# Two transformer layers on one core: experts over routed tiles of 128 rows instead of over all rows

### What is the reference?

```python
x = L0_attn_x                                  # (8, 256, 128)
xn = _layernorm(x, axis=-1)
x = x + _L0_attn_ref(xn, ...) + _L0_ffn_ref(xn, ...)   # 16 query heads, 4 key heads of size 8; 8 experts
xn = _layernorm(x, axis=-1)
x = x + _L1_attn_ref(xn, ...) + _L1_ffn_ref(xn, ...)   # 16 heads with RoPE; FP4-quantized MLP, width 352

def _L0_ffn_ref(x, gate_w, gate_up_w, down_w):         # E = 8 experts, F = 256, TOP_K = 2
    router_probs = jax.nn.softmax(x_flat @ gate_w, axis=-1)
    top_k_probs, top_k_idx = jax.lax.top_k(router_probs, TOP_K)
    top_k_probs = top_k_probs / jnp.sum(top_k_probs, axis=-1, keepdims=True)
    gate_up = jnp.einsum('nd,edh->enh', x_flat, gate_up_w)
    hidden = jax.nn.silu(gate_up[..., :F]) * gate_up[..., F:]
    expert_out = jnp.einsum('enf,efd->end', hidden, down_w)
    sel = jnp.take_along_axis(jnp.transpose(expert_out, (1, 0, 2)), top_k_idx[:, :, None], axis=1)
    return jnp.sum(sel * top_k_probs[:, :, None], axis=1)
```

### What was edited?

The loop over rows is unrolled to one long list of steps over 16 row-layers, 0 to 7 for layer 0 and 8 to 15 for layer 1, and layer 0 of all rows goes ahead of layer 1. Routing is done for all 2048 tokens at once: 2 of 8 experts each make 4096 routed rows, and "pick" and "cnt" compute each one's place in a list sorted by expert, in which every expert begins at a multiple of 128, so that 39 tiles hold any distribution. "sc" scatters the normalized rows (high and low float16 parts) to DRAM by 32 indirect DMAs, "ld" loads them as tiles, and each tile goes through "te" (transpose), "up" (gate and up projection, with the expert's weights addressed by a register), "ht" (transpose of the product) and "dn" (down projection); "sy" stores three tiles at a time to DRAM. "gy" gathers both results of each token by 32 indirect DMAs, and "cb" weighs and adds them. Silu is written with Tanh. Normalizing and the last product of the quantization move from VectorE to GpSimd, the queues and the q/k/V tiles get a second buffer for even and odd rows, and the PSUM bank of the expert accumulator becomes a third "side" bank. The core of the diff (indented lines are within loops over ORDER, one on each engine):

```diff
+TT = ROWS * QT
+TOPK = 2
+TILES = TT * TOPK + E - 1
+LOADS = [(0, 3), (3, 15), (15, 27), (27, 39)]
+YG = 3
...
+    ("s", 1, 15), ("split", 0, 0), ("st", 0, 6), ("split", 0, 1), ("m", 1, 0), ("rt", 6, 0), ("split", 0, 2),
...
+    ("st", 3, 10), ("st", 3, 11), ("wo", 0, 0), ("st", 3, 12), ("fp4w", 0, 2), ("pv", 3, 1), ("sc", 6, 0),
+    ("sc", 7, 0), ("ld", 0, 0), ("te", 0, 0), ("te", 1, 0), ("s", 4, 0), ("at", 1, 0), ("s", 4, 1), ("up", 0, 0),
+    ("te", 2, 0), ("qk", 6, 0), ("st", 3, 13), ("s", 4, 2), ("ht", 0, 0), ("up", 1, 0), ("up", 2, 0), ("s", 4, 3),
...
+    ("s", 6, 15), ("ot", 4, 0), ("sy", 12, 0), ("s", 7, 0), ("s", 7, 1), ("s", 7, 2), ("s", 7, 3), ("s", 7, 4),
...
+    ("s", 7, 12), ("gy", 0, 0), ("fp4t", 0, 0), ("sm", 6, 0), ("gy", 1, 0), ("cb", 0, 0), ("gy", 2, 0), ("s", 7, 13),
+    ("s", 7, 14), ("s", 7, 15), ("st", 6, 0), ("st", 6, 1), ("ln", 8, 0), ("st", 6, 2), ("la", 8, 0), ("xq", 8, 0),
...
-    "side": {"fg": 2, "moe": 1, "m": 1, "xt": 1, "rt": 1, "qk": 1, "pt": 1, "v": 1, "ot": 1,
...
-BANKS = {"side": 2, "ring": 4, "group": 4}
...
+BANKS = {"side": 3, "ring": 4, "group": 4}
...
+                elif name == "ld":
+                    if j == 0:
+                        sp.wait_ge(scattered, 16 * TT * TOPK)
+                        sp.wait_ge(wgu_split, 4)
+                    lo, hi = LOADS[j]
+                    sp.dma_start(xst_t[:, lo:hi, :], xs_d[lo * P:hi * P, :].rearrange("(t p) d -> p t d", p=P)
+                                 ).then_inc(xs_in[j], 16)
...
+                    pe.wait_ge(both_set, 1)
...
+                elif name == "te":
+                    if j in [lo for lo, _ in LOADS]:
+                        pe.wait_ge(xs_in[ld_of(j)], 16)
+                    bank, full = claim(unit("side", step))
+                    for c in range(2):
+                        last = pe.transpose(bank[:].bitcast(F16)[:, c * P:(c + 1) * P],
+                                            xst_t[:, j, c * D:(c + 1) * D], ident16[:])
...
+                    expert[j] = pe.value_load(tile_e[0:1, j:j + 1], min_val=0, max_val=E - 1)
+                    evacuated(("te", j, 0), step)
+                    bank, full = claim(unit("side", step))
+                    cols_up = bass.ds(expert[j] * (2 * FF), 2 * FF)
+                    pe.matmul(bank[:], xe[p][:, 0, :], wgu16[:, 0, cols_up], start=True, stop=False)
+                    pe.matmul(bank[:], xe[p][:, 1, :], wgu16[:, 0, cols_up], start=False, stop=False)
+                    pe.matmul(bank[:], xe[p][:, 0, :], wgu16[:, 1, cols_up], start=False, stop=True).then_inc(full, 1)
...
+                elif name == "ht":
+                    evacuated(("up", j, 0), step)
+                    bank, full = claim(unit("side", step))
+                    for c in range(FC):
+                        last = pe.transpose(bank[:, c * P:(c + 1) * P], hid[p][:, c * P:(c + 1) * P], ident[:])
+                    last.then_inc(full, 1)
...
+                elif name == "dn":
+                    evacuated(("ht", j, 0), step)
+                    bank, full = claim(unit("side", step))
+                    for c in range(FC):
+                        last = pe.matmul(bank[:, 0:D], hT[p][:, c, :], wdn[:, bass.ds(expert[j] * (FC * D) + c * D, D)],
+                                         start=(c == 0), stop=(c == FC - 1))
+                    last.then_inc(full, 1)
...
+                    act.activation(xe[p][:].rearrange("p c n -> p (c n)"), bank[:].bitcast(F16)[:, 0:2 * P],
+                                   ACT.Copy).then_inc(rd, 1)
...
+                    act.activation(th[p][:], bank[:, 0:FF], ACT.Tanh, scale=0.5 / W_UP).then_inc(th_set, 1)
...
+                    act.activation(hT[p][:].rearrange("p c n -> p (c n)"), bank[:, 0:FF], ACT.Copy).then_inc(rd, 1)
...
+                    act.activation(ysb[g % 2][:, j % YG, :], bank[:, 0:D], ACT.Copy).then_inc(rd, 1)
...
+                elif name == "sc":
+                    if j == 0:
+                        pool.wait_ge(slot_set, 1)
+                        pool.wait_ge(xs_zeroed, 16)
+                    pool.wait_ge(xhl_set, j + 1)
+                    for t in range(QT * j, QT * j + QT):
+                        for k in range(TOPK):
+                            pool.indirect_dma_start(xs_d, bass.IndirectOffsetOnAxis(slot[:, k * TT + t:k * TT + t + 1], 0),
+                                                    xhl[:, t, :, :].rearrange("p c d -> p (c d)"), None
...
+                elif name == "gy":
+                    if j == 0:
+                        for c in range(2):
+                            pool.wait_ge(y_stored[c], 16 * len(range(c, TILES // YG, 2)))
+                    if j >= 2:
+                        pool.wait_ge(x1_set, j - 1)
+                    for q in range(QT):
+                        for k in range(TOPK):
+                            at = k * TT + QT * j + q
+                            pool.indirect_dma_start(ygat[p][:, q, k, :], None, y_d,
+                                                    bass.IndirectOffsetOnAxis(slot[:, at:at + 1], 0)
...
+                elif name == "cb":
+                    rows = slice(QT * j, QT * j + QT)
+                    pool.wait_ge(y_in[p], 64 * (j // 2 + 1))
+                    if j == 0:
+                        pool.wait_ge(share_set, 1)
+                    y4 = ygat[p][:].rearrange("p q k d -> p (q k) d")
+                    s4 = share[:, rows, :].rearrange("p q k -> p (q k)")
+                    link(pool.tensor_tensor(y4, y4, s4[:, :, None].broadcast_to([P, QT * TOPK, D]), ALU.mult))
+                    link(pool.tensor_tensor(ysum[:], ygat[p][:, :, 0, :], ygat[p][:, :, 1, :], ALU.add))
+                    h, v = unit("side", ("wo", j, 0))
+                    pool.wait_ge(side_read[h], v)
+                    pool.tensor_tensor(x[:, rows, :], x[:, rows, :], ysum[:], ALU.add).then_inc(x1_set, 1)
...
+                    link(dve.scalar_tensor_tensor(th[p][:], th[p][:], 1.0, bank[:, 0:FF], ALU.add, ALU.mult))
...
+                    dve.tensor_tensor(hid[p][:], th[p][:], bank[:, FF:2 * FF], ALU.mult).then_inc(rd, 1)
```

More of the change, by code:

```diff
@@ L62 @@
 PRED = float(np.float32(1.0) - np.float32(2.0 ** -24))
+ROUND = 1.5 * 2.0 ** 23
 ORDER = [
[14 rows of a table removed]
[L94 to L102, removed]
-]
@@ L106 @@
[L106 to L121, removed]
@@ L124 @@
[L124 to L137, removed]
@@ L139 @@
[L139 to L155, removed]
[152 rows of a table added]
+]
@@ L160, with layer, ld_of @@
+def layer(j):
+    return j // ROWS
+def ld_of(t):
+    return next(c for c, (lo, hi) in enumerate(LOADS) if lo <= t < hi)
 UNITS = {
-    "side": {"fg": 2, "moe": 1, "m": 1, "xt": 1, "rt": 1, "qk": 1, "pt": 1, "v": 1, "ot": 1,
-             "at": 1, "hqt": 1, "q": 1, "xqt": 1, "fp4t": 1, "fin": 1},
+    "side": {"xt": 1, "rt": 1, "cnt": 1, "te": 1, "up": 1, "ht": 1, "dn": 1, "v": 1, "qk": 1, "q": 1,
+             "m": 1, "ot": 1, "at": 1, "wo": 1, "xqt": 1, "fg": 2, "hqt": 1, "fin": 1, "fp4t": 1},
@@ L213, in sections @@
[L213 to L232, removed]
@@ new lines, in uses, with unit, latest @@
+def uses():
+    at = {}
+    for kind, takes in UNITS.items():
+        n = 0
+        for step in ORDER:
+            if step[0] in takes:
+                at[kind, step] = n
+                n += takes[step[0]]
+    return at
+AT = uses()
+def unit(kind, step, n=0):
+    k = AT[kind, step] + n
+    return k % BANKS[kind], k // BANKS[kind] + 1
+def latest(kind, steps, own=None):
+    last = {}
+    for k, step in sorted((AT[kind, step], step) for step in steps):
+        last[k % BANKS[kind]] = unit(kind, step)
+    if own is not None:
+        last.pop(unit(kind, own)[0], None)
+    return list(last.values())
@@ L309, in two_layers @@
         wdT = sb("wdT", [P, 3, D])
[L310 removed]
+        half = sb("half", [P, TT])
         unused = sb("unused", [P, 4])
[L314 to L319 removed]
@@ new lines, in two_layers @@
+        xst = sb("xst", [P, TILES * 2 * D], F16)
+        wgu = xst[:, 0:2 * E * 2 * FF].bitcast(F32)
+        xst_t = xst[:].rearrange("p (t d) -> p t d", d=2 * D)
+        x = sb("x", [P, TT, D])
+        stats = sb("stats", [P, 2 * TT, 6])
+        mv = sb("mv", [P, 2 * TT, 2])
+        veps, rstd = sb("veps", [P, 2 * TT]), sb("rstd", [P, 2 * TT])
+        xn = [sb(f"xn{n}", [P, QT, D]) for n in range(2)]
+        turned = sb("turned", [P, ROWS * TOK])
+        xnT = [turned[:].rearrange("p (b t) -> p b t", b=ROWS), sb("xnT1", [P, 2, TOK])]
@@ new lines, in two_layers @@
+        tile_i, tile_no = sb("tile_i", [P, TILES], I32), sb("tile_no", [P, TILES])
+        lower = sb("lower", [P, E, E])
+        count = sb("count", [P, TT + 1, E])
+        need, begin, ends = sb("need", [P, E]), sb("begin", [P, E]), sb("ends", [P, E])
+        part = sb("part", [P, E, E])
+        place = sb("place", [P, TT, E])
+        slot_f = sb("slot_f", [P, TOPK, TT])
+        slot = sb("slot", [P, TOPK * TT], U32)
+        tile_f = sb("tile_f", [P, TILES])
```

(164 more changed lines are left out.)

1233 lines of the change are left out of this document (579 added, 654 removed), and 159 rows, old and new, of the table ORDER.

### What does the profiler show before the change?

One profiled execution on the slowest core, in us unless ns is written; L12 is line 12 of the kernel. 1 busy time (PEld: TensorE's weight loads), 2 busy tenths in 40 slices (PEclk: granted clock), 3 DMA queues, 4 the chain that ended last, 5 costly groups with the idle time before them and its releaser, 6 DMA issues.

```text
span 540.3 us, 12238 instructions
## 1 busy us (share of the span) xinstructions
PE 459.5 (85%) x3969; PEld 331.6 (61%) x3969; DVE 393.6 (73%) x1013; ACT 292.9 (54%) x634; POOL 176.1 (33%) x253
## 2 busy tenths in 40 slices
PE   0367787989999899988998999999999999988646
PEld 0246655865588557865687568855785578745234
DVE  1877827987688968895798778886789589843560
ACT  1421275347942885367735794388536863677053
POOL 0624403640364106520453036411651054203000
PEclk9998998999999999999999999999999999999768
DMA  8051003200420023001310032003200130000100
GB/s 257 24 183 41 2 20 110 71 3 4 130 69 4 11 60 121 18 10 48 104 47 12 21 109 69 12 1 110 87 2 11 53 116 27 12 4 16 55 3 11
DMA packets 30773, 27.94 MB, mean 52 GB/s; under 512 B 5272, under 2 KB 28024, under 8 KB 29720
## 3 DMA queue, kind: packets, MB, share of 16 engines
q1 hardware_dynamic: 29032, 24.36, 14.7%
q10 hardware_dynamic: 1712, 3.21, 1.8%
HBM read 21.04 MB, written 6.66 MB: 51 GB/s over the span
## 4 chain that ended last, share of the span: by engine, by line
PE 41%; DVE 27%; ACT 11%; issue 10%; DMA 5%; SPq 3%; POOL 2%; DVEq 0%; ACTq 0%; POOLq 0%
DVE nm L1117 11%; ACT ex L847 7%; PE pvb L597 6%; PE ring L567 5%; PE acc L691 5%; PE ring L578 4%; PE side L678 4%; PE side L680 4%; PE side L679 3%; PE side L698 3%; DVE hu L1130 2%; DMA wv<-in_wv_dram 2%; PE side L557 1%; DVE fam L966 1%; DVE fv L973 1%
## 5 line engine op out<-in xcount | busy, mean ns | idle before, releaser
L1117 DVE TENSOR_REDUCE nm<-ring 128x2 f32<-128x512 f32 x256 | 163.5, 684 | 20.8 <-PE ring L567 19.8
L847 ACT ACTIVATE ex<-ring 128x512 f32<-128x512 f32 x256 | 135.9, 611 | 30.4 <-PE ring L578 29.7
L922 POOL TENSOR_TENSOR hT<-hu,pb 128x256 f32<-128x256 f32 x128 | 94.1, 747 | 76.1 <-DVE hu L1130 53.3
L862 ACT ACTIVATE sg<-side 128x256 f32<-128x256 f32 x128 | 48.9, 382 | 101.5 <-PE side L680 101.5
L567 PE MATMUL ring<-kst,qst 128*128 128x256 f16 x512 | 90.7, 284 | 9.1 <-DMA kst<-k_d 6.0
L578 PE MATMUL ring<-qst,kst 128*128 128x256 f16 x512 | 86.5, 279 | 13.2 <-DMA qst<-m_d 4.7
L678 PE MATMUL side<-xT,wgu 128*128 128x256 f16 x256 | 70.9, 277 | 7.6 <-DVE hu L1130 6.5
L691 PE MATMUL acc<-wdn,hT 128*128 128x128 f32 x512 | 71.8, 278 | 1.9 <-POOL hT L922 1.9
L578 PEld LDWEIGHTS ring<-qst,kst 128*128 128x128 f16 x512 | 42.8, 100 | 46.2 <-ACT ex L847 15.6
L597 PE MATMUL pvb<-ex,vaug 128*32 128x256 f32 x1024 | 69.7, 385 | 1.5 <-ACT ex L847 1.4
L679 PE MATMUL side<-xT,wgu 128*128 128x256 f16 x256 | 70.5, 275 | 0.0
(11 more groups left out here) (147 smaller groups left out, 607.1 us busy)
## 6 DMA issues: line engine op xcount, KB each, us to landing
pb<-p_d SPq DMA_DIRECT2D x8, 1024.0 KB, 4.7
qst<-q_d SPq DMA_DIRECT2D x64, 52.0 KB
q_d<-qk SPq DMA_DIRECT2D x16, 192.0 KB, 2.6
kst<-k_d SPq DMA_DIRECT2D x64, 48.0 KB
wgu<-in_wgu_dram ACTq DMA_DIRECT2D x1, 2048.0 KB, 9.2
k_d<-qk SPq DMA_DIRECT2D x8, 192.0 KB, 2.4
xin<-in_x_dram SPq DMA_DIRECT2D x8, 128.0 KB, 2.1
out_dram<-xout SPq DMA_DIRECT2D x8, 128.0 KB, 1.9
```

What stands on the lines that cost most here:

```text
L847: act.activation(ex[:, g, n % GRP, :, :], ring[h][:], ACT.Exp, scale=SCALE[l]).then_inc(ring_read[h], 1)
L862: act.activation(sg[:, n % HB, :], bank[:, 0:TOK], ACT.Silu, scale=1.0 / W_UP).then_inc(sg_set, 1)
L922: pool.tensor_tensor(hT[:, n % HB, :], hu[:, n % HB, :], pb[:, n // FC, :], ALU.mult).then_inc(hT_set, 1)
L1117: dve.tensor_reduce(nm[l][:, n % GRP, n // GRP, :], ring[h][:], AX_X, ALU.max, negate=True).then_inc(ring_read[h], 1)
```

### How long did it take before?

| | value |
|---|---|
| median of 3 runs | 541.13 us (539.65 to 541.73) |
| profiled execution | 542.14 us |
| its span | 540.3 us |
| TensorE matmul (PE) busy | 459.5 us, 85% |
| VectorE (DVE) busy | 393.6 us, 73% |
| ScalarE (ACT) busy | 292.9 us, 54% |
| GpSimd (POOL) busy | 176.1 us, 33% |
| mean granted TensorE clock | 0.975 |

### What was expected?

TensorE was taken to bound the kernel, falling from 459 to about 386 us; with about 9% of waits and 35 us of start and drain, 386 x 1.09 + 35 gave about 456 us, range 424 to 496.

### Faster or slower?

Change in run time: -11.6%.

The kernel after took 478.52 us (median, 477.05 to 479.58), the kernel before 541.43 us beside it: 62.9 us less, a ratio of 0.884 with a 95% interval of 0.882 to 0.886.

A forecast was written before the change was run, and what follows sets the result against it.

The forecast's parts named there:

- TensorE's work: Whole kernel: 141 us of expert matmuls removed, 68 us of tile work added; TensorE falls from 459 to about 386 us.
- VectorE's work: Whole kernel: loses 53.8 us of L1130 and some 20 us to GpSimd, gains 33 and 10; 394 to about 360 us.
- The tiles' 33 us: VectorE in the 39 tiles: two operations of 0.42 us per tile, 33 us.
- The row maxima: Max reductions on VectorE: stay at 163.5 us, so nothing below 400 us is in sight.
- The waits: TensorE over the run: about 9% of waits, from a nearly full VectorE and two round trips through DRAM.
- start and drain: Both ends of the kernel: some 35 us, as before the change.
- The 5%: Kernel before: the present share of waits, which the forecast raised to about 9% for the kernel after.
- TensorE bounds the kernel, so that relieving it is the gain: Kernel before: TensorE bounds it, busy 61.86 of 65 us in a stretch standing for one batch row; VectorE next, 52.20 us.
- VectorE in layer 1: Layer 1 of the kernel after: VectorE, nearly as full as TensorE, now sets the pace.
- The way to the other side: Layer 1 waits for all 39 tiles; 64 exposed indirect DMAs add 80 to 110 us, near 555 us; slower: 0.06.

### Why was the prediction right, and where it erred?

The forecast was 456 us with a range of 424 to 496; the kernel took 478.5 us. The direction and the range held, the size of the gain was forecast at 85 us and was 63. In one sentence: less TensorE work was worth 13 us in the old order and 37 in the new, the new order with all that came with it 26 and 50, and the 63 us are the two together, where the forecast took the relief of TensorE for nearly the whole.

**TensorE's work: right in size, by two errors that offset each other.** The forecast counted 141 us of expert matmuls off and 68 us of tiles on, and put TensorE at 386 us; it was 389.9. The tiles cost 56 us by the starts in the trace, 12 less than forecast, as two float32 transposes take 0.22 us and not 0.44 and two float16 ones 0.12 and not 0.2. But with 141 off and 56 on, the busy time fell by 69.6 us and not by 85; it is a union of instructions, in which a matmul that a wait follows counts in full, and the clock was lower (0.956 against 0.975). That the total came within 4 us is luck.

**VectorE's work: over-sized.** Forecast about 360 us, measured 338.6. The tiles' 33 us were right (32.8). The row maxima, forecast to stay at 163.5 us, took 159.3; where the rest of the 21 us lies was not taken apart.

**The waits: the step that failed.** The sum took 9% of TensorE's time as waits and 35 us for start and drain, 70 us in all; it was 85.2 us, of which 12 lie in the first 20 us and 6 in the last 55. So start and drain were over-sized at 35 us (18), and the waits between were under-sized at 9% (35 us): they were 67 us, 17% of TensorE's busy time. Of these, 46 us lie in three places: 17 us from 20 to 100 us, where only layer-0 attention is there to do; 11 us around the first tile, and 17 us from 220 to 300 us, where layer 1 begins. The granted clock of 0.86 to 0.92 in these stretches adds to their length; by its mean over the run (0.956 of 475.1 us, 0.975 of 540.3) that is at most 21 us, against 14 before, an estimate. The same sum can be tried on the kernel before, whose time was known: 459.5 x 1.05 + 35 gives 517 us for a span of 540.3, 23 us short, about what the forecast then missed by. The 5% came from a stretch of 65 us taken for one row; by the stores of the output a row took 58.0 us, and the time outside TensorE's busy time was 80.8 us.

**TensorE bounds the kernel, so that relieving it is the gain: only in part.** This is the main finding. Taking 70 us of expert matmuls out of the kernel before, in its own order, gave 13 us (541.4 to 528.6; 13.6 against the 542.1 measured beside it). Doubling TensorE's tile work in the kernel after, so that its expert work comes near the old one, cost 37 us (478.5 to 515.4):

| | much TensorE expert work | little |
|---|---|---|
| old order, with its buffers and division of work | 541.4 us | 528.6 us |
| new order, with its own | 515.4 us | 478.5 us |

Read along the rows, less TensorE work is worth 13 or 37 us; down the columns, the rest of the change (layer 0 first, unrolled, more buffers, fewer and smaller evacuations, work moved to GpSimd) is worth 26 or 50 us. The 63 us are the two together, and 24 of them exist only with both. The table is not exact: the expert work by the starts is 141 and 71 us in the first row and 112 and 56 in the second, and the second row also has the smaller VectorE load of the tiles (32.8 against 53.8 us). Leaving half of the experts out on every engine, in the old order, gave 27.6 us, so that relieving the other engines as well is worth some 14 us there, which the table counts with the rest of the change. TensorE was then waiting 22.8 us for the row maxima's trip through DRAM, which it had waited 4.7 us for before, at a granted clock of 0.92. In the old order the expert matmuls filled the gaps of one row's attention; when they go, the gaps show. The new order has tiles and the attentions of other rows to put there: it still waits 7.2 us for that trip.

**VectorE in layer 1: right.** The forecast said that it would set the pace there. It was 36 to 37 of 40 us busy from 300 to 420 us, and putting normalization and the last quantizing product back on it cost 11.2 us. This part of the rest of the change is shown; how the remainder divides between layer 0 first, the second buffers and the third side bank stays open.

**The way to the other side: the cost came, the exposure did not.** The rival was that an indirect DMA costs GpSimd 1.27 us or more and that 64 of them are exposed, for 555 us. They are 1.25 to 1.27 us apart (0.95 us busy and 0.30 us of issue), some 80 us of GpSimd in all, but replacing all with plain DMAs on SyncE saved only 12.7 us. Up to the store of the last tiles that kernel was only 0.9 us ahead (232.9 against 233.8 us). That does not price the scatter: its last plain DMAs had their data by 45 us and were held by SyncE's own list until 108.7 us, so that the last one left at 113.2 us as before. In the kernel after, TensorE waited 8.5 us for the first tile; how much of that a cheaper scatter would save stays open. The gathers cost, since they stand before the normalization of layer 1 in GpSimd's order, and VectorE waited 6.98 us for it at one place; behind the store of the last tiles the kernel with plain DMAs was 10.1 us shorter.

A GpSimd that is busy with each indirect DMA has a reason that a page states: by the Trainium skill, "DMA: Bandwidth & Descriptors", section "SWDGE vs HWDGE vs iDMA", a core of GpSimd computes the descriptors of the DMAs issued from there in software, while hardware generates them for SyncE's. The traces agree that GpSimd is held for longer: 948 ns for an indirect gather of 128 rows, 432 ns of SyncE's queue for a plain DMA of as many bytes. How much of the difference lies in the addressing by index and how much in who issues, no run here separates.

### What carries over to other kernels?

An engine that is 95% busy bounds a kernel only until the first microseconds of its work are gone: before counting a saving in full, look at what its work covers (round trips, the chain of one row's attention), and have independent work to put there. Try the sum of a forecast on the kernel whose time is known first; here that would have shown 23 us missing. Cutting work and reordering are to be forecast together: here they gave 13 and 26 us each alone and 63 together. An indirect DMA of 128 rows held GpSimd for 0.95 us, more than an addition of 128 x 256 (0.73 us), so look at what stands behind it in that engine's order and who waits for that.

### What was not expected of the hardware?

- The float32 transposes of a tile cost half of what the forecast took: two of 128 columns 0.22 us together (177.25 to 177.47), where the four records of the down matmuls of the same size take 0.44 us. A float32 transpose is one record in the trace, a float32 matmul of 128 columns two.
- Moving the normalization of 128 x 128 to GpSimd costs 810 ns there, 489 ns when it is put back on VectorE (343 ns in the kernel before); moving it together with the last quantizing product paid all the same, 11.2 us.
- A shorter operation on another engine need not come earlier. The chain that ended last in the kernel after runs through GpSimd's scatters from 69 to 113 us; with scatters of 432 ns on SyncE in place of 962 ns the last one left at the same time, as SyncE's list held it. That does not clear the chain of being the cause: it shows what moving it there was worth.
